# A graph layer pair on one core: edge lists read in 96-row transfers, the source list once; two lookup codes moved behind the last dense chunk; edge passes interleaved with the last late layers

## The chip, the core and the metric

The kernel runs on one core of a Trainium2 chip. The core has five engines with queues of their own: PE (TensorE), DVE (VectorE), ACT (ScalarE), POOL (GpSimd) and SP (SyncE, which here only issues DMAs). They meet through semaphores. The metric is the device time in microseconds, the median of several runs.

## What is computed

Two graph layers over 100,000 nodes with 64 features and 25,000 edges. The edges are sorted by target. The first layer is a normalised neighbour sum, the second a message network. Each is added to its input and followed by a layer norm:

```python
    def _L0_gnn_ref(x, edge_index):
        src, dst = edge_index[0], edge_index[1]
        deg = jnp.ones((N,), dtype=x.dtype).at[src].add(jnp.asarray(1.0, x.dtype))
        dinv = jax.lax.rsqrt(deg)
        w = dinv[src] * dinv[dst]
        y = jax.ops.segment_sum(w[:, None] * x[src], dst, num_segments=N)
        return y + (dinv * dinv)[:, None] * x

    def _L1_gnn_ref(node_vectors, edge_vectors, edge_indices, ...):
        node_i = node_vectors[edge_indices[:, 0]]
        node_j = node_vectors[edge_indices[:, 1]]
        h = _gelu(jnp.concatenate([node_i, node_j, edge_vectors], axis=1) @ W_m1 + b_m1)
        messages = _gelu(h @ W_m2 + b_m2)
        boxes = jax.ops.segment_sum(messages, edge_indices[:, 1], num_segments=...)
        c = _gelu(jnp.concatenate([node_vectors, boxes], axis=1) @ W_c1 + b_c1)
        return node_vectors + _gelu(c @ W_c2 + b_c2)

    x = _layernorm(x + _L0_gnn_ref(x, edge_index), axis=-1)
    x = _layernorm(x + _L1_gnn_ref(x, edge_attr_32, edge_index_t, ...), axis=-1)
```

## The kernel before

Nodes are cut into 49 chunks (`CH`) of 2048, 16 to a partition; the last chunk has 1696 nodes and so 106 partitions. Edges are cut into 49 chunks of 4 tiles of 128. Most nodes have no incoming edge, so the kernel computes every node as if it had none ("dense") and then corrects those that have ("edges"). The stages, with what drives them:

1. *Start.* The target list is read into `rwin`, the source list into `rsrc` (for the histogram of degrees) and once more into `rsorted` (for the index tables), all in `xT`, as 98 rows of 256 edges, of which 97 are full. SP issues the transfers of the target list (L394 to L400), ACT those of the source list (L482 to L487). VectorE tests whether the targets are sorted (L973, L975, the flag at L987); GpSimd would sort them otherwise, and says `s_sorted` when the lists can be used. From L1032 on VectorE makes the rows of indices, with a helper `place` for the position of a node in the degree table, once for targets and once for sources. PE transposes them (L731). Then comes the histogram: 196 tiles, one-hot columns by VectorE and ACT (L1025, L1026, L506, L509), matmuls by PE (L721).
2. *GpSimd's first gathers.* From the moment the indices are there, GpSimd gathers 8 tiles of node rows a chunk (L1463) and one tile of degrees (L1471), beside the stages 3 and 4.
3. *Dense.* A pipelined loop over 49 chunks. ACT issues the load of a chunk two chunks ahead (L477), VectorE normalises (L1146, L1160, L1176), ACT stores the result to `x1t` (L544). The first 31 chunks (`NOW`) go on through the layers on PE and ACT and are stored to the output (L551). The last 18 are "late": they are only stored, to `x1t` and to a copy `x1m` (L547), and go through the layers in stage 5. During the late chunks VectorE makes the tables of degrees (`table_parts`, `table_steps`).
4. *Sums pass.* For each edge chunk the degrees of its nodes are looked up. ACT makes the codes: `codes(c)` compares a row `l_row` with four thresholds and writes `zT` or `outb` in turn (L534). PE multiplies them with the table (`look`, L824), VectorE selects (L1207). Sources are looked up four chunks ahead of targets (`AHEAD`), so the codes are numbered from -4; codes -4 to -1 hold three tiles (384 columns), the others seven (896). The rows come from DRAM by SP's `rows_in` (look_t at L444, look_s at L447, the mask at L452), with two slots: a row transfer waits until ACT has made the code that used its slot (`q_hot`), and a code waits for its row (`q_row`) and, because it overwrites `zT` or `outb`, for the look two before (`q_look`). In the same pass VectorE sums over the edges of a target (L1265) and normalises, and GpSimd scatters the results into `x1t` (L1490).
5. *Late layers.* `dense_late` takes chunks 31 to 48 through the layers, pipelined with a skew of 4 on ACT, 2 on PE and 3 on VectorE. Beside them GpSimd gathers the source rows of the edges from `x1t` (L1502), all 49 chunks.
6. *Edge passes.* `messages` runs the message network over the 49 edge chunks, from the last to the first. It begins when ACT, PE and VectorE have all ended their late layers (`r_start`, three increments); SP waits for the same before it loads edge attributes and masks (`load_e`, L462, L467). GpSimd sends the results out (L1511) when all source gathers are issued.

The order on each engine is the order in which the code is written. In the dense loop of ACT the first two codes stand in the passes of chunks 41 and 42:

```python
                if c.n in (NOW + 10, NOW + 11):
                    codes(Chunk(2, -AHEAD // 2, c.n - NOW - 10))
```

## Time and profile before

| | us |
|---|---|
| median of 3 runs | 1473.85 |
| range of the runs | 1473.14 to 1475.58 |
| the profiled execution | 1476.55 |
| its span, first to last instruction | 1474.9 |
| busy: PE, DVE, ACT, POOL | 1084.3, 1163.6, 882.9, 1079.3 |
| granted TensorE clock, mean | 0.904 of full speed |

The span is that of one profiled execution; the times of the runs are taken without it. DMAs issued by an engine's queue are shown under SPq, ACTq or with POOL's instruction. Matmul ends are modelled. The stages overlap, so their lengths are read from the first and last rows of a line.

### The profile page before, as it was taken

How to read it: one execution, taken by the hardware profiler on the slowest of the kernel's cores; microseconds unless marked ns; L12 is line 12 of the kernel's file. 1: busy time of each engine (PE TensorE's matmuls, PEld its weight loads, DVE VectorE, ACT ScalarE, POOL GpSimd, SP SyncE). 2: the span in 40 equal slices, each digit the busy share in tenths (PEclk: the TensorE clock that was granted, in tenths of full speed). 3: DMA queues.
4: the chain of work that ended last, by engine and by line, in shares of the span. 5: the costliest groups of instructions: out<-in, count | busy, mean ns of one | idle time of the engine just before them, and what ended most of it. 6: DMA issues, size and time to landing. Idle time of an engine off the chain costs nothing.

```text
span 1474.9 us, 25154 instructions
## 1 busy us (share of the span) xinstructions
PE 1084.3 (74%) x6947; PEld 677.9 (46%) x6947; DVE 1163.6 (79%) x3897; ACT 882.9 (60%) x1782; POOL 1079.3 (73%) x1048
## 2 busy tenths in 40 slices
PE   3993777777771112888888885788857999999970
PEld 1221344434430102887878784344433555555540
DVE  5997899999998985899999997255653777777760
ACT  1992666666661123788888885566633666666640
POOL 3887777777777777777655655777777777777775
PEclk9995999999995555999999997699987999999995
DMA  6102456555667674633333320245334332322300
GB/s 167 32 20 50 151 193 189 173 177 189 192 192 258 223 237 134 144 64 73 74 72 74 73 71 30 66 137 153 109 98 99 80 79 77 77 75 70 73 25 7
DMA packets 118957, 165.06 MB, mean 112 GB/s; under 512 B 57286, under 2 KB 74603, under 8 KB 118751
## 3 DMA queue, kind: packets, MB, share of 16 engines
q10 hardware_dynamic: 32839, 99.32, 19.6%
q1 hardware_dynamic: 53068, 34.56, 11.3%
q0 software_dynamic: 32928, 29.73, 9.3%
q8 instruction: 54, 0.88, 0.3%
q14 instruction: 68, 0.56, 0.1%
HBM read 91.89 MB, written 77.51 MB: 115 GB/s over the span
## 4 chain that ended last, share of the span: by engine, by line
PE 30%; POOL 19%; issue 15%; DVE 13%; ACT 10%; DMA 10%; ACTq 0%; POOLq 0%; DVEq 0%; SPq 0%
POOL out_dram L1511 10%; POOL x_all L1502 9%; PE ps L824 8%; PE ps L792 6%; PE ps L721 6%; DMA x_all<-x1t,idx 4%; PE ps L798 4%; PE ps L776 4%; ACT zT L534 2%; PE ps L765 2%; DVE xT L1207 2%; ACT zT L582 2%; DMA x1m<-x_in 2%; ACT outb L534 2%; DVE v_e L1249 2%
## 5 line engine op out<-in xcount | busy, mean ns | idle before, releaser
L1463 POOL DMA_INDIRECT x_all<-in_x_dram,idx x392 | 426.6, 1088 | 140.6 <-issue 119.2
L1490 POOL DMA_INDIRECT x1t<-x_all,idx x196 | 193.1, 985 | 108.0 <-issue 107.1
L1511 POOL DMA_INDIRECT out_dram<-x_all,idx x196 | 203.7, 1039 | 59.7 <-issue 58.2
L1502 POOL DMA_INDIRECT x_all<-x1t,idx x196 | 201.0, 1025 | 61.4 <-issue 52.1
L824 PE MATMUL ps<-xT,zT 128*128 128x196 f16 x1400 | 131.4, 255 | 72.9 <-ACT zT L534 72.9
L792 PE MATMUL ps<-xT,wx_d 64*96 64x512 f32 x392 | 139.2, 645 | 42.3 <-ACT cT L571 26.6
L824 PEld LDWEIGHTS ps<-xT,zT 128*128 128x128 f16 x1400 | 123.8, 100 | 76.6 <-ACT zT L534 55.2
L824 PE MATMUL ps<-xT,outb 128*128 128x196 f16 x1344 | 123.6, 252 | 5.1 <-ACT outb L534 5.1
L824 PEld LDWEIGHTS ps<-xT,outb 128*128 128x128 f16 x1344 | 116.9, 99 | 7.8 <-ACT outb L534 5.5
L534 ACT ACTIVATE zT<-cT,step_r 128x896 f16<-128x896 f16 (+2 forms) x108 | 97.7, 974 | 36.8 <-PE ps L824 19.0
L577 ACT ACTIVATE sq<-x_in 128x1024 f32<-128x1024 f32 x49 | 51.5, 1051 | 106.5 <-DVE x_in L1160 106.5
L776 PE MATMUL ps<-centre,zT 128*128 128x128 f32 x784 | 100.3, 283 | 13.8 <-DVE outb L1183 9.6
L798 PE MATMUL ps<-cT,wc 96*64 96x512 f32 x392 | 105.2, 642 | 3.6 <-ACT cT L652 3.6
L765 PE MATMUL ps<-ident,x_in 128*128 128x128 f32 x392 | 57.1, 292 | 67.9 <-ACT zT L582 38.9
L534 ACT ACTIVATE outb<-cT,step_r 128x896 f16<-128x896 f16 (+2 forms) x104 | 93.8, 972 | 21.2 <-PE ps L824 18.0
L776 PEld LDWEIGHTS ps<-centre,zT 128*128 128x128 f32 x784 | 95.7, 199 | 15.8 <-issue 15.8
L765 PEld LDWEIGHTS ps<-ident,x_in 128*128 128x128 f32 x392 | 45.7, 149 | 111.0 <-DVE x_in L1176 62.3
L792 PEld LDWEIGHTS ps<-xT,wx_d 64*96 64x96 f32 x392 | 36.9, 163 | 107.8 <-issue 100.8
L721 PE MATMUL ps<-outb 128*128 128x392 bf16 x392 | 82.8, 341 | 1.9 <-DVE outb L1026 1.6
L1358 DVE TENSOR_TENSOR_SCAN x_in<-x_in,ps 64x512 f32<-64x512 f32 x49 | 62.9, 1284 | 23.9 <-PE ps L906 21.6
L571 ACT ACTIVATE cT<-ps,bc 96x512 f32<-96x512 f32 x124 | 77.8, 678 | 2.1 <-PE ps L792 2.0
L1207 DVE SCALAR_TENSOR_TENSOR xT<-iota_cf,lcol,ps 128x196 f32<-128x196 f16 x196 | 70.2, 415 | 8.0 <-PE ps L824 8.0
(184 smaller groups left out, 2557.1 us busy)
## 6 DMA issues: line engine op xcount, KB each, us to landing
x_in<-in_x_dram ACTq DMA_DIRECT2D x48, 512.0 KB, 4.2
x1t<-x_in ACTq DMA_DIRECT2D x48, 512.0 KB, 4.7
out_dram<-outb ACTq DMA_DIRECT2D x48, 512.0 KB
x_in<-next_t SPq DMA_DIRECT2D x49, 256.0 KB, 3.4
x1m<-x_in ACTq DMA_DIRECT2D x17, 512.0 KB, 4.4
x_in<-x1m ACTq DMA_DIRECT2D x17, 512.0 KB, 4.6
x_all<-in_x_dram,idx POOLq DMA_INDIRECT x392
cT<-look_t SPq DMA_DIRECT2D x49, 128.0 KB
```

What stands on the lines that cost most here:

```text
L534: ins = act.activation(l_hot[c.slot][:, i, looked(c)], l_row[:, c.slot, looked(c)], ACT.Sign, bias=step_r[:, i:i + 1])
L721: mm = pe.matmul(hist[:, b, :], ha[slot], hb[slot][:, b * half:(b + 1) * half], start=first, stop=last)
L765: mm = pe.transpose(ps_xT[:, i, (k % 4) * P:(k % 4 + 1) * P], x_in[:, n.slot, k * P:(k + 1) * P], ident[:, :])
L776: mm = pe.matmul(ps_z[s][:, k * P:(k + 1) * P], zT[:, s, k * P:(k + 1) * P], centre[:, :], start=True, stop=True)
L792: pe.matmul(ps[0:HC, 2 + half, :], wx_d[half * D:(half + 1) * D, :], xT[half * D:(half + 1) * D, s, i * 512:(i + 1) * 512], start=True, st ...
L798: mm = pe.matmul((ps_o2 if n.late() else ps_xT)[half * D:(half + 1) * D, i, :], wc2[0:HC, :], cT[0:HC, half * FREE + i * 512:half * FREE + ...
L824: mm = pe.matmul(ps_look[unit % 3][i], l_hot[b.slot][:, g, t * P:(t + 1) * P], steps[:, g, a, :], start=g == 0 and a == 0, stop=g == LQ - ...
L1207: ins = dve.scalar_tensor_tensor(l_sel[t], iota_cf[:, 0:LC], at_col[:, tile:tile + 1], ps_look[unit % 3][i], ALU.is_equal, ALU.mult, accum ...
L1463: pool.indirect_dma_start(x_e[:, c, t, h, :], None, x, at(c, h * TPC + t)).then_inc(g_x[c % 4], 16)
L1490: pool.indirect_dma_start(x1t, at(c, 2 * TPC + t), x_e[:, c, t, 1, :], None, bounds_check=N - 1, oob_is_err=False).then_inc(q_sc[c % 4], 16)
L1502: pool.indirect_dma_start(x_e[:, k, t, 0, :], None, x1t, at(k, t)).then_inc(r_ga[n % 4], 16)
L1511: pool.indirect_dma_start(out, at(k, 3 * TPC + t), x_e[:, k, t, 0, :], None, bounds_check=N - 1, oob_is_err=False).then_inc(r_sc[n % 4], 16)
```

## The change

- *Lists.* The target list's middle rows come in one transfer of 96 rows (95 and one single row before). The source list comes in three pieces, 96 rows, one row and the rest, and only once: `rsorted` is gone, `rsrc` stays as it was read (its temporary is now `rtm3`), and the index tables are made from it, with one more operation that limits the node number. ACT no longer waits for the second reading before the attribute copy.
- *Codes.* ACT's codes -4 and -3 stand in passes `CH` and `CH + 1` of the dense loop, those after the last chunk.
- *Passes.* `r_start` is gone. On ACT, PE and VectorE `late_then_edges` runs the late layers of chunks 31 to 48 and then the four passes that drain their pipeline in turn with the first four edge passes. Waits on single buffers take the place of the common one, and the edge attributes lie in `cT`, since `sq` is still in use.

```diff
+def late_then_edges(late, edges):
+
+    each_chunk(late, 4, 0, NOW)
+    for k in range(CH + 4):
+        if k < 4:
+            late(Chunk(4, (CH + k) // 4, (CH + k) % 4))
+        edges(Chunk(4, k // 4, k % 4))
...
-        rsorted = xT[0:ROWS, 1, 0:RE].bitcast(I32)
+        rtm3 = xT[0:ROWS, 1, 0:RE].bitcast(I32)
...
-        eattr = [sq[:, 1, i * TPC * DE:(i + 1) * TPC * DE] for i in range(4)]
+        eattr = [cT[:, i * TPC * DE:(i + 1) * TPC * DE] for i in range(4)]
...
-            sp.dma_start(rwin[1:ROWS - 2, :], bass.AP(dst.tensor, RE - 1, [[RE, ROWS - 3], [1, RE + 2]])).then_inc(s_win, 16)
             sp.wait_ge(s_edge, 3)
-            sp.dma_start(rwin[ROWS - 2:ROWS - 1, :],
-                         dst[edge - RE - 1:edge + 1].rearrange("(q e) -> q e", q=1)).then_inc(s_win, 16)
+            sp.dma_start(rwin[1:ROWS - 1, :], bass.AP(dst.tensor, RE - 1, [[RE, ROWS - 2], [1, RE + 2]])).then_inc(s_win, 16)
...
-            sp.wait_ge(r_start, 3)
+            sp.wait_ge(d_T, 2 * CH)
+            sp.wait_ge(d_o, CH)
...
             act.wait_ge(s_hfill, 1)
-            act.dma_start(rsrc[0:full, :], src[0:full * RE].rearrange("(q e) -> q e", e=RE)).then_inc(s_hsrc, 16)
+            act.dma_start(rsrc[0:full - 1, :], src[0:(full - 1) * RE].rearrange("(q e) -> q e", e=RE)).then_inc(s_hsrc, 16)
+            act.dma_start(rsrc[full - 1:full, :],
+                          src[(full - 1) * RE:full * RE].rearrange("(q e) -> q e", q=1)).then_inc(s_hsrc, 16)
             act.dma_start(rsrc[full:full + 1, 0:E - full * RE],
                           src[full * RE:E].rearrange("(q e) -> q e", q=1)).then_inc(s_hsrc, 16)
-            act.wait_ge(s_edge, 4)
-            act.dma_start(rsorted[0:full, :], src[0:full * RE].rearrange("(q e) -> q e", e=RE)).then_inc(s_rows, 16)
-            act.dma_start(rsorted[full:full + 1, 0:E - full * RE],
-                          src[full * RE:E].rearrange("(q e) -> q e", q=1)).then_inc(s_rows, 16)
-            act.wait_ge(s_rows, 32)
-            act.wait_ge(s_win, 64)
+            act.wait_ge(s_hsrc, 48)
+            act.wait_ge(s_win, 48)
...
-                if c.n in (NOW + 10, NOW + 11):
-                    codes(Chunk(2, -AHEAD // 2, c.n - NOW - 10))
+                if c.n in (CH, CH + 1):
+                    codes(Chunk(2, -AHEAD // 2, c.n - CH))
...
-            each_chunk(dense_late, 4, 4, NOW)
-            act.sem_inc(r_start, 1)
-            act.wait_ge(r_start, 3)
...
-            each_chunk(messages, 4, 4)
+            late_then_edges(dense_late, messages)
...
-            dve.wait_ge(s_rows, 32)
             here, prev, nxt = rwin[:, 1:RE + 1], rwin[:, 0:RE], rwin[:, 2:RE + 2]
...
-            dve.tensor_copy(rows[:, 0, :], rsorted)
+            dve.tensor_scalar(rows[:, 0, :], rsrc, float(N - 1), None, ALU.min)
...
-            place(rsorted, rscol, rlook[1], 11)
+            then(dve.tensor_scalar(rtmp, rsrc, float(N - 1), None, ALU.min), s_ri, 12)
+            place(rtmp, rscol, rlook[1], 12)
```

In the order of the changed kernel the line numbers are its own: L488 to L491 are the source list's transfers, L538 the codes (L534 before), L548 and L551 the stores to `x1t` and `x1m` (L544, L547), L581 the square (L577).

The start of ACT's queue, before and then now:

```order
L482 DMA xT<-in_src_dram 97x256
L483 DMA xT<-in_src_dram 1x168
L486 DMA xT<-in_src_dram 97x256
L487 DMA xT<-in_src_dram 1x168
L491 DMA attrs<-in_edge_attr_dram 64x12500
L494 DMA attrs<-mask 88x32
L477 DMA x_in<-in_x_dram 128x1024 x4
```

```order
L488 DMA xT<-in_src_dram 96x256
L489 DMA xT<-in_src_dram 1x256
L491 DMA xT<-in_src_dram 1x168
L495 DMA attrs<-in_edge_attr_dram 64x12500
L498 DMA attrs<-mask 88x32
L483 DMA x_in<-in_x_dram 128x1024 x4
```

The second pair of transfers of the list is gone, and the single row has a transfer of its own.

ACT's queue at the end of the dense loop, before and then now; 128x384 are codes -4 to -1, 128x896 the first full ones, and 106x1024 the stores of the last chunk:

```order
L577 ACTIVATE sq<-x_in 128x1024
L544 DMA x1t<-x_in 128x1024
L547 DMA x1m<-x_in 128x1024
L544 DMA x1t<-x_in 106x1024
L547 DMA x1m<-x_in 106x1024
L534 ACTIVATE zT<-cT,step_r 128x384 x4
L534 ACTIVATE outb<-cT,step_r 128x384 x4
L534 ACTIVATE zT<-cT,step_r 128x896 x4
L534 ACTIVATE outb<-cT,step_r 128x896 x4
```

```order
L581 ACTIVATE sq<-x_in 128x1024
L548 DMA x1t<-x_in 128x1024
L551 DMA x1m<-x_in 128x1024
L538 ACTIVATE zT<-cT,step_r 128x384 x4
L548 DMA x1t<-x_in 106x1024
L551 DMA x1m<-x_in 106x1024
L538 ACTIVATE outb<-cT,step_r 128x384 x4
L538 ACTIVATE zT<-cT,step_r 128x384 x4
L538 ACTIVATE outb<-cT,step_r 128x384 x4
L538 ACTIVATE zT<-cT,step_r 128x896 x4
L538 ACTIVATE outb<-cT,step_r 128x896 x4
```

All four short codes now stand in a row here, one of them ahead of the last store. Before, the first two stood eight passes earlier.

PE's queue where late layers and edge passes meet, before and then now; the 16 or 8 matmuls with `centre` belong to the last two late chunks, the rows with `x_all` open an edge pass:

```order
L798 MATMUL ps<-cT,wc 64x512 x4
L776 MATMUL ps<-centre,zT 128x128 x16
L905 MATMUL ps<-ident,x_all 128x128 x4
L906 MATMUL ps<-ident,sq 128x128
L878 MATMUL ps<-x_in,wm 80x512
```

```order
L801 MATMUL ps<-cT,wc 64x512 x4
L779 MATMUL ps<-centre,zT 128x128 x8
L911 MATMUL ps<-ident,x_all 128x128 x4
L912 MATMUL ps<-ident,cT 128x128
L779 MATMUL ps<-centre,zT 128x128 x8
L880 MATMUL ps<-x_in,wm 80x512
```

The first edge pass now opens ahead of the last late chunk's centring.

## Rows read from the trace of the kernel before

**Rows 1.** The page's chain that ended last, by line, shares of the span:

```profile
POOL out_dram L1511 10%; POOL x_all L1502 9%; PE ps L824 8%; PE ps L792 6%; PE ps L721 6%; DMA x_all<-x1t,idx 4%; PE ps L798 4%; PE ps L776 4%; ACT zT L534 2%; PE ps L765 2%; DVE xT L1207 2%; ACT zT L582 2%; DMA x1m<-x_in 2%; ACT outb L534 2%; DVE v_e L1249 2%
```

**Rows 2.** GpSimd's timeline: start us, length us, engine, line, operation [idle before <-releaser]:

```profile
941.69 0.99 POOL L1502 DMA_INDIRECT x_all<-x1t,idx  x1 [1.94 <-DMA x1t<-x_all,idx]
...
1202.38 1.02 POOL L1511 DMA_INDIRECT out_dram<-x_all,idx  x1 [0.31 <-issue]
...
1464.47 0.98 POOL L1511 DMA_INDIRECT out_dram<-x_all,idx  x1 [0.30 <-issue]
```

**Rows 3.** VectorE's line L1374; PE's timeline at the first edge pass:

```profile
L1374 DVE TENSOR_TENSOR x_all<-ps,sm x49: 424/424/425, 1142.4 to 1433.1; 128x256 f32<-128x256 f32 x49
...
1115.50 1.09 PE L905 MATMUL ps<-ident,x_all 128*128 128x128 f32 x4 [18.84 <-DMA sq<-attrs]
```

**Rows 4.** Stages: stretch; busy us (count) of PE, PEld, DVE, ACT, POOL; clock, DMA, GB/s:

```profile
620.00:900.00 280.00, 237.00 (x2640) 224.20 (x2638) 270.82 (x1590) 241.55 (x675) 181.09 (x185) 1.00 0.33 71
```

**Rows 5.** Timeline of the start, all engines:

```profile
1.76 0.58 ACTq L482 DMA_DIRECT2D xT<-in_src_dram  x1
...
2.05 0.25 SPq L400 DMA_DIRECT2D xT<-in_dst_dram  x1
...
3.29 4.29 ACTq L487 DMA_DIRECT2D xT<-in_src_dram  x1
...
6.12 0.42 DVE L973 TENSOR_TENSOR zT<-xT 98x256 f32<-98x256 int32 x1 [1.92 <-DMA xT<-in_dst_dram]
...
11.02 0.29 DVE L978 TENSOR_SCALAR xT<-xT 98x256 int32<-98x256 int32 x1 [4.01 <-DMA xT<-in_src_dram]
...
14.45 0.35 DVE L1017 COPY hcol<-ps 128x196 f32<-128x196 f32 x1
...
19.47 0.43 DVE L1032 TENSOR_TENSOR zT<-xT 98x256 f32<-98x256 int32 x1 [4.67 <-DMA xT<-in_src_dram]
...
21.47 0.29 DVE L1051 TENSOR_SCALAR xT<-xT 98x256 int32<-98x256 int32 x1
```

**Rows 6.** The chain in order of time, 480 to 640 us: start, length, what:

```profile
548.43 11.71 DMA x_in<-in_x_dram
```

**Rows 7.** Timelines of VectorE and ACT in the late part of the dense loop:

```profile
518.65 1.23 DVE L1176 SCALAR_TENSOR_TENSOR x_in<-drstd,x_in 128x1024 f32<-128x1024 f32 x1
...
519.17 1.12 ACT L534 ACTIVATE outb<-cT,step_r 128x384 f16<-128x384 f16 x2 [2.35 <-DMA x1m<-x_in]
519.91 0.33 ACTq L544 DMA_DIRECT2D x1t<-x_in  x1
```

**Rows 8.** Timelines of ACT, SyncE and PE where the sums pass starts:

```profile
567.40 0.45 ACTq L547 DMA_DIRECT2D x1m<-x_in  x1
...
571.06 2.13 ACT L534 ACTIVATE zT<-cT,step_r 128x384 f16<-128x384 f16 x4 [7.11 <-DVE x_in L1176]
...
582.93 3.84 ACT L534 ACTIVATE zT<-cT,step_r 128x896 f16<-128x896 f16 x4 [7.72 <-DMA cT<-look_s]
...
573.22 0.32 SPq L444 DMA_DIRECT2D cT<-look_t  x1
...
573.25 4.10 PE L824 MATMUL ps<-xT,zT 128*128 128x196 f16 x24 [47.79 <-ACT zT L534]
...
586.83 7.10 PE L824 MATMUL ps<-xT,zT 128*128 128x196 f16 x56 [6.76 <-ACT zT L534]
```

**Rows 9.** DMA issues: out<-in, queue, count, median us from issue to landing:

```profile
out_dram<-x_all,idx POOLq DMA_INDIRECT x196, 2.2
```

**Rows 10.** Timelines of VectorE and GpSimd: two places where a GpSimd instruction is long:

```profile
1062.56 1.23 DVE L1312 SCALAR_TENSOR_TENSOR zT<-xT,zT 128x1024 f32<-128x1024 f32 x1 [2.28 <-ACT zT L656]
...
1125.20 1.22 DVE L1368 TENSOR_TENSOR_SCAN x_in<-x_in,xT 64x512 f32<-64x512 f32 x1 [0.86 <-ACT xT L691]
...
1062.68 1.93 POOL L1502 DMA_INDIRECT x_all<-x1t,idx  x1 [0.30 <-issue]
...
1125.30 1.87 POOL L1502 DMA_INDIRECT x_all<-x1t,idx  x1 [0.30 <-issue]
```

More of the change, by code:

```diff
@@ L680, in messages @@
                     act.wait_ge(r_tm, c.n + 1)
+                    if c.n == 0:
+                        act.wait_ge(d_zT, CH)
                     if c.n >= 4:
@@ L877, in messages @@
                         pe.wait_ge(r_hg, m.n)
+                    else:
+                        pe.wait_ge(d_og, CH)
                     pe.matmul(ps_h, wm1[:, :], xin[m.slot], start=True, stop=False)
@@ L886, in messages @@
                         pe.wait_ge(r_out, z.n - 1)
+                    else:
+                        pe.wait_ge(d_out, CH)
                     for t in range(TPC):
@@ L903, in messages @@
                         pe.wait_ge(r_et, c.n)
+                    else:
+                        pe.wait_ge(d_Ts, 2 * CH)
                     for t in range(TPC):
@@ L915, in messages @@
                         pe.wait_ge(r_cg, g.n)
+                    else:
+                        pe.wait_ge(d_out, CH)
                     pe.matmul(ps_c, wc1[:, :], xin[g.slot], start=True, stop=True).then_inc(r_c, 1)
-            each_chunk(messages, 4, 4)
+            late_then_edges(dense_late, messages)
         @block.vector
@@ L956, in _ @@
             dve.memset(rsrc, OFF).then_inc(s_hfill, 1)
-            dve.memset(rsorted[last, :], 0).then_inc(s_edge, 1)
             dve.memset(sort_i[0:1, 0:1], -1).then_inc(s_guard, 1)
@@ L968, in _ @@
             then(dve.memset(centre[D:P, D:P], -1.0 / D), s_centre, 3)
[L971 to L972 removed]
+            dve.wait_ge(s_edge, 3)
+            dve.wait_ge(s_win, 48)
             dve.tensor_tensor(rows[:, 0, :], rwin[:, 1:RE + 1], rwin[:, 2:RE + 2], ALU.is_gt).then_inc(s_rank, 1)
@@ L980, in _ @@
             dve.wait_ge(s_rank, 3)
-            dve.tensor_scalar(rsrc, rsrc, 11, 4, ALU.arith_shift_right, ALU.logical_shift_left).then_inc(s_rank, 1)
+            dve.tensor_scalar(rtm3, rsrc, 11, 4, ALU.arith_shift_right, ALU.logical_shift_left).then_inc(s_rank, 1)
             dve.wait_ge(s_rank, 4)
-            dve.tensor_tensor(rows[:, 7, :], rsrc, rtm2, ALU.add).then_inc(s_hidx, 1)
+            dve.tensor_tensor(rows[:, 7, :], rtm3, rtm2, ALU.add).then_inc(s_hidx, 1)
             dve.tensor_copy(rows[:, 6, :], rtmp).then_inc(s_hidx, 1)
```

29 lines of the change are left out of this document (9 added, 20 removed).

## The prediction, made before the changed kernel ran

> **What bounds the kernel now.** I read the chain of work that ended last first [rows 1], then the queue of the engine at its end. The chain's two largest lines are GpSimd's: the results out (L1511) and the source gathers (L1502). The timeline of GpSimd [rows 2] shows them as one stretch: its first source gather starts at 941.69 us, released by the landing of the last scatter of the sums pass; the first result goes out at 1202.38 and the last at 1464.47. These are 392 instructions (196 of each kind), most of them 0.94 to 0.98 us long with 0.30 us between them. So from 941.69 on GpSimd alone sets the end, unless a result is not ready. It is: VectorE's last operation of an edge pass (L1374) starts first at 1142.4 and last at 1433.1 [rows 3]. GpSimd issues the last chunk's four results at 1464.47 - 3 x 1.29 = 1460.6, so the last one waits there for 1460.6 - 1433.5 = 27 us, the first for 1202.4 - 1142.8 = 60 us.
>
> What comes before 941.69 counts one for one. The table by stage says of the sums pass that VectorE is busy 270.82 of 280 us [rows 4], and GpSimd's last scatters only follow it. So the question is when the sums pass starts and whether it keeps its pace. Its start hangs on the end of the dense loop, and that on the histogram, and that on the lists read at the very start.
>
> **Part 1, the lists.** In the timeline of the start [rows 5] the first source list (97 rows, issued at 1.76 us) is there at 11.02, when L978 begins, and the second reading of the same list, whose last piece is issued at 3.29, only at 19.47, when L1032 begins. VectorE had ended L1017 at 14.45 + 0.35 = 14.80. The small pieces on SyncE's queue, the last issued at 2.05, were there at 6.12: 4.1 us. The first list thus lands 9.3 us after its issue and the second 8.4 us after the first, as if the two queued for the same hardware. Another slow one is the load of the last dense chunk, 106 rows, with 11.71 us [rows 6]. The Trainium skill (DMA: Bandwidth & Descriptors, the section on why a DMA increments its semaphore by 16) says that the number of DMA engines is the largest one up to 16 that divides the slow dimension: 1 for 97 rows, 2 for 106, 16 for 96. Both rows agree with it.
>
> After the change the source comes in three pieces on the same queue. With 0.58 us for an issue the third begins at 1.76 + 2 x 0.6 = 2.95. With the 4.1 us of the small pieces it is there at 7.0, 4.0 us before 11.02. The range is 5.4 (a 2.4 us landing) to 9.3 (a piece that takes as long as the last list did behind the first, less 2). L978 to L1017 follow in the same distance: 14.80 - 4.0 = 10.8. Then nothing waits for a second reading any more: L1032 starts at 10.85 in place of 19.47, **8.6 us earlier**. GpSimd's word that the list is sorted is the next in line. It comes from the same flag (L987) that VectorE branches on, and VectorE is past its branch by 14.45 at the latest, so I give it no cost; if it were 1 us later than VectorE's, 1 us of the gain would go. One operation is added ahead of the second `place`, of the kind of L1051: 0.29 us and a semaphore, **+0.33 us**, on the path, since VectorE's histogram operations stand behind it. The cast at L1034 turns into a minimum of the same price (L1034 and L1035 are twins), and a memset in the first 2 us goes: nothing. What is moved up with it is the attribute copy and the loads of the first chunks. They now run beside the first gathers, and nobody waits for them before the dense loop, 100 us later. Part 1 gives **-8.3 us**, between -5.9 and -9.9, and it is passed on to everything up to the sums pass.
>
> **Part 2, the first lookup codes.** Before, ScalarE makes codes -4 and -3 in the passes of chunks 41 and 42. Do they cost anything there? The second stands at 519.17 [rows 7]. VectorE's L1176, for which the store behind it waits, runs from 518.65 to 519.88, and that store is issued at 519.91, while the codes still run. So it is VectorE that sets the pace there, and taking the codes away gains nothing.
>
> In their new place, behind the last dense chunk, they stand in front of what is now the start of the sums pass. All times of this part are on the old clock [rows 8]. Code -4 comes behind the store at 567.40, so at 567.9 to 570.0. Code -3 comes behind the last store, 571.06 to 573.2, where code -2 is now. Each code frees a slot, and SyncE fills it for the code two further: the transfer for -2 was issued long ago before, and is now issued at 570.07. How long does it take? The pair for code 0 (look_t and look_s) was issued from 573.22 and was there at 582.93: 9.7 us, beside the two 106-row stores of the last chunk. A transfer that meets little takes 2.2 us [rows 9]; the rest, 7.5, I split over the two. One alone is then there at 570.07 + 2.2 + 3.8 = 576.0. PE's first look behind an idle stretch, 4.10 us long, is over by 574.2 and does not bind. So code -2 runs from 576.0 to 578.1, where it ran to 573.2. The pair for code 0 is issued at 578.1, and the stores are still in the way (if the load's 11.71 us is a measure for one such transfer, the two take till about 594). With the same 9.7 us it lands at 587.8 in place of 582.93. PE's look 0, which starts behind code 0 (586.83 before), the looks 1 and 2 right behind it, and VectorE's selections all follow. This is **+4.9 us**. Below: if a lone transfer takes 2.2 us, code -2 waits for the look until 574.2 and the sum is +3.1. Above: if it takes 9.7, code -2 begins at 579.8 and the sum is +8.7. I take the middle, since the row it is nearest to has twice the data beside the same stores. Whether the later start hurts the pace afterwards: from look 1 on the chain is PE's own, and nothing there is new.
>
> **Part 3, the interleaved passes.** Three engines no longer meet before the first edge pass, and SyncE's first attribute load no longer waits for the end of the late layers. PE idles 18.84 us there now, until that load lands [rows 3]; at most the 4.1 us of a small transfer of it would remain, so edge passes will start some 15 us earlier. All of that widens the margins of 27 and 60 us in front of GpSimd. It moves no GpSimd instruction. **0 us**. If that cover were gone it would be worth those 15 us.
>
> **Sum.** -8.6 + 0.3 + 4.9 + 0 = **-3.4 us**. The profiled execution took 1476.55 us with a span of 1474.9; it would take 1473.2. The median of the runs is 1473.85, 2.7 under the profiled one; with the same difference the forecast is **1470.5 us**. About 0.2% (2.95 us) is what a measurement of this kernel can tell from no change, so the forecast lies just past the edge, at 1470.9.
>
> **Rivals.**
> *The delay of part 2 is hidden.* If VectorE, which is only 97% busy in the sums pass, wins it back, -8.3 remains: 1465.5. For it: 9 us of idle time in 280. Against: the idle time is there in the cycle of three engines, not at its start.
> *The lone transfer takes as long as the pair.* +8.7 against -8.3: +0.4, 1474.3. For it: both meet the same stores.
> *The list is no earlier.* If the source still lands at 11.02, only the second reading is saved: 19.47 - 14.85 - 0.33 = 4.3, against 4.9: +0.6, 1474.5. For it: the whole-row copies to DRAM share the engines in those microseconds. Against: the small pieces took 4.1 us in the same time.
> *Slower: GpSimd stalls more often.* Some of GpSimd's instructions last about 0.95 us longer than their neighbours. One at 1062.68 lasts 1.93 while VectorE's L1312, which reads two SBUF operands, runs from 1062.56; one at 1125.30 lasts 1.87 beside L1368 (1125.20) [rows 10]. There is one for nearly every late chunk, but only some 14 for the 49 edge passes (counted in GpSimd's timeline from 1116 on): it depends on how the two beats fall. About 14 passes will be moved under other GpSimd instructions than before. If each of them stalls one, 14 x 0.93 = 13 us are added on the bound engine: 1483. It turns slower from 7 more stalls than now (3.4 + 2.95 over 0.93). The Trainium skill (SBUF — State Buffer) describes VectorE and GpSimd as sharing a port pair with an exclusive lock; the two pairs of rows look like that. Against it: the edge passes that did run under source gathers from 1140 to 1202 stalled none. The same mechanism can also remove stalls, at most the 14: 1457.
>
> **Chances.** Forecast as worked out (1468 to 1473): 0.50. Delay hidden: 0.13. Lone transfer as slow as the pair: 0.12. List no earlier: 0.07. More stalls: 0.08. Fewer stalls: 0.05. The remaining 0.05 is spread evenly over the signs. In the forecast's own case 0.30 lies below 1470.9. Faster: 0.30 + 0.13 + 0.05 + 0.02 = 0.50. Same: 0.20 + 0.12 + 0.07 + 0.02 = 0.41. Slower: 0.09. The range 1464.5 to 1476 leaves out the two stall cases and little else.
>
> **What would show it.** Part 1: L1032's successor starts near 10.9, with no wait for a source transfer. Part 2: on ScalarE four codes of 128x384 in a row behind the last dense chunk; the wait for look_s ahead of the first 128x896 code; PE's first 56-matmul look about 3.4 us before 586.83, so near 583.4. Part 3: edge passes start some 15 us earlier, and GpSimd's chain shows no wait for L1374's successor. GpSimd's first source gather near 938.3, and 523 us from there to its last result. The forecast is wrong if that stretch is not 523 us within 3 (stalls), if the first 56-matmul look starts at 578 or at 587 (part 2), or if VectorE waits for a transfer behind the branch (part 1).

## The result and the profile of the changed kernel

| | before | after |
|---|---|---|
| median, us | 1473.85 (5 runs, 1470.70 to 1477.07) | 1464.92 (5 runs, 1461.55 to 1466.39) |
| profiled execution, us | 1476.55, span 1474.9 | 1465.04, span 1463.0 |

The ratio is 0.9933, with a 95% interval from 0.9912 to 0.9955: 8.9 us faster. The forecast was 3.4 us faster, 1470.5. The measured time lies inside the range (1464.5 to 1476), at its lower end. The direction was right; the size was too small by more than half. The two profiled executions lie 11.5 us apart and not 8.9: the one of before is 2.7 us above its median, the one of after 0.1. The cuts of the span below are made in these two.

The page of the changed kernel, its chain that ended last (shares by line), answers to [rows 1]. It has the same shape:

```profile
POOL out_dram L1514 10%; POOL x_all L1505 9%; PE ps L827 8%; PE ps L795 6%; PE ps L724 6%; DMA x_all<-x1t,idx 4%; PE ps L801 4%; PE ps L779 4%; ACT zT L538 3%; PE ps L768 2%; DVE xT L1214 2%; ACT zT L586 2%; DVE v_e L1256 2%; ACT t_e L613 2%; ACT cT L575 1%
```

One entry of [rows 1] is gone: the stores of x1m, 2% before, are no longer in this row. That is a hint at a cost which the prediction had priced at nothing. GpSimd's timeline (start, length, engine, line, operation, idle before it) answers to [rows 2]:

```profile
929.69 0.99 POOL L1505 DMA_INDIRECT x_all<-x1t,idx  x1 [1.97 <-DMA x1t<-x_all,idx]
...
1191.87 1.02 POOL L1514 DMA_INDIRECT out_dram<-x_all,idx  x1 [0.30 <-issue]
...
1452.89 0.98 POOL L1514 DMA_INDIRECT out_dram<-x_all,idx  x1 [0.30 <-issue]
```

The first source gather stands at 929.69, 12.0 us before the old 941.69. From there to the last result it is 523.2 us, where it was 522.8. GpSimd still sets the end, and the whole gain was made before that gather. VectorE's last operation of an edge pass (L1374 is L1378 now) and PE's first matmul of the first edge pass, which answer to [rows 3]:

```profile
L1378 DVE TENSOR_TENSOR x_all<-ps,sm x49: 424/424/425, 1106.4 to 1397.1; 128x256 f32<-128x256 f32 x49
```

```profile
1076.62 0.63 PE L911 MATMUL ps<-ident,x_all 128*128 128x128 f32 x4 [1.29 <-issue]
```

The edge passes come 36.0 us earlier (1142.4 to 1106.4, 1433.1 to 1397.1), which is 24 us more than the common 12. The 18.84 us that PE waited for the attributes are 1.29 now. None of it reaches the end. The stage of the sums pass, 280 us taken 12 us earlier than in [rows 4] (busy us and counts of PE, PEld, DVE, ACT, POOL; clock, DMA, GB/s), keeps its pace: VectorE is busy 270.29 us with the same 1590 instructions.

```profile
608.00:888.00 280.00, 236.60 (x2634) 223.77 (x2633) 270.29 (x1590) 240.89 (x674) 182.45 (x187) 1.00 0.33 71
```

The start, from the timelines of ACT and VectorE, answers to [rows 5]:

```profile
2.76 0.23 ACTq L491 DMA_DIRECT2D xT<-in_src_dram  x1
...
4.23 0.44 DVE L980 TENSOR_TENSOR zT<-xT 98x256 f32<-98x256 int32 x1 [0.45 <-DMA xT<-in_dst_dram]
4.30 0.63 ACTq L495 DMA_DIRECT2D attrs<-in_edge_attr_dram  x1
...
5.04 0.28 DVE L985 TENSOR_SCALAR xT<-xT 98x256 int32<-98x256 int32 x1
...
8.45 0.35 DVE L1024 COPY hcol<-ps 128x196 f32<-128x196 f32 x1
...
8.84 0.43 DVE L1038 TENSOR_TENSOR zT<-xT 98x256 f32<-98x256 int32 x1
...
14.92 0.28 DVE L1069 TENSOR_SCALAR xT<-xT 98x256 int32<-98x256 int32 x1
```

L985 was L978, L1038 was L1032, and L980 is the test of the target list, L973 before. The source list is in use at 5.04 instead of 11.02, without a wait: ScalarE's L495, which waits for all pieces of both lists, goes out at 4.30, and L985 comes directly behind the test, which had waited for the target list until 4.23 (6.12 before). Further on L1038 follows the copy at 8.45 with no wait: 8.84 instead of 19.47, 10.6 us earlier. L1069 is the added operation.

The end of the dense loop and the start of the sums pass, from the timelines of ACT, SyncE and PE, answer to [rows 8]:

```profile
552.53 2.13 ACT L538 ACTIVATE zT<-cT,step_r 128x384 f16<-128x384 f16 x4 [4.08 <-issue]
...
559.47 2.13 ACT L538 ACTIVATE zT<-cT,step_r 128x384 f16<-128x384 f16 x4 [1.71 <-DMA cT<-look_s]
565.40 2.13 ACT L538 ACTIVATE outb<-cT,step_r 128x384 f16<-128x384 f16 x4 [3.80 <-DMA cT<-look_s]
...
561.63 0.32 SPq L449 DMA_DIRECT2D cT<-look_t  x1
```

The chain in order of time over the same stretch (start, length, what), and what came before it:

```profile
529.28 4.09 DMA x1m<-x_in
533.44 11.23 DMA x_in<-in_x_dram
...
554.69 4.76 DMA cT<-look_s
...
561.99 7.92 DMA cT<-look_s
...
573.82 7.61 PE ps L827 x56
```

Here is where the larger part of the error sits. The codes moved as the change says, and the look does wait for them, but PE's first 56-matmul look is at 573.82, not near the 583.4 of the forecast.

To see where the time went I cut the span at the same instructions in both traces. The pieces are: start to L1032; from there to the first one-hot of the histogram (L1025); the histogram up to L1083; the dense chunks by VectorE's centring (L1160 before), the last of which is chunk 48; from that to the first 128x896 code (code 0); to GpSimd's first source gather; to its last result. Between L1083 and the centring of chunk 0 lie 10.69 us in both; that stretch is left out of the table. All times in us, each the distance between two starts:

| stretch | before | after | change |
|---|---|---|---|
| start to L1032 | 19.47 | 8.84 | -10.63 |
| to the first one-hot | 9.91 | 10.66 | +0.75 |
| to L1083 | 83.77 | 82.78 | -0.99 |
| dense chunks 0 to 47 | 424.92 | 424.25 | -0.67 |
| chunk 47 to 48 | 12.88 | 8.92 | **-3.96** |
| chunk 48 to code 0 | 21.29 | 23.79 | **+2.50** |
| code 0 to the source gather | 358.76 | 359.76 | +1.00 |
| to the last result | 522.78 | 523.20 | +0.42 |

They add up to -11.58, the shift of the last result (1464.47 to 1452.89). Two rows carry the surprise: the list gave 9.9 net where 8.3 was forecast, and chunk 48 gained 4 us that the prediction did not know of.

The last load explains the gap in front of chunk 48. VectorE's first operation on that chunk waits for it, before and then now:

```profile
560.17 1.22 DVE L1146 TENSOR_REDUCE dsum<-x_in 128x16 f32<-128x1024 f32 x1 [5.95 <-DMA x_in<-in_x_dram]
```

```profile
544.69 1.22 DVE L1153 TENSOR_REDUCE dsum<-x_in 128x16 f32<-128x1024 f32 x1 [2.01 <-DMA x_in<-in_x_dram]
```

The stores in the chain of before from 500 to 600 us:

```profile
513.41 5.17 DMA x1m<-x_in
...
520.27 6.47 DMA x1m<-x_in
...
527.66 6.25 DMA x1m<-x_in
...
534.83 6.32 DMA x1m<-x_in
...
542.07 6.30 DMA x1m<-x_in
```

Each load waits on ScalarE's queue for the landing of the x1m store that used its slot. Before the first code (-4) that landing took 4.2 us (issued at 504.83, the load at 509.01); behind code -4 the stores land in 5.2 and then in 6.3 to 6.5 us until the end. The code does not make a store go out late: the one behind it goes out 8.6 us after the store before it, and not 6.85, in the kernels with late codes as well, since VectorE has a step of the table to make there. It is the landing that grows. In all seven traces with late codes that are kept, the next load goes out 4.0 to 4.3 us behind each of these stores. So in the kernel before the last load (106 rows, [rows 6]) is issued at 548.43, only 0.33 us ahead of chunk 47's centring at 548.76. After the change it is issued at 533.44, 3.78 us ahead of 537.22. That lead and the load's own length (11.7 against 11.2) make the 3.96.

### The profile page after: what moved, and what is told of

Same layout as the page of the kernel before. It is cut to its first block, busy times and chain, and to the rows that moved or that the text cites. A ratio compares the mean times of both kernels' runs of the same rounds, so it can differ in the third digit from the quotient of the medians.

```text
span 1463.0 us, 25153 instructions
## 1 busy us (share of the span) xinstructions
PE 1074.2 (73%) x6947; PEld 671.3 (46%) x6947; DVE 1163.8 (80%) x3897; ACT 882.0 (60%) x1782; POOL 1080.3 (74%) x1048
## 4 chain that ended last, share of the span: by engine, by line
PE 31%; POOL 20%; issue 15%; DVE 15%; ACT 11%; DMA 8%; POOLq 0%; ACTq 0%; DVEq 0%; SPq 0%
POOL out_dram L1514 10%; POOL x_all L1505 9%; PE ps L827 8%; PE ps L795 6%; PE ps L724 6%; DMA x_all<-x1t,idx 4%; PE ps L801 4%; PE ps L779 4%; ACT zT L538 3%; PE ps L768 2%; DVE xT L1214 2%; ACT zT L586 2%; DVE v_e L1256 2%; ACT t_e L613 2%; ACT cT L575 1%
## 5 line engine op out<-in xcount | busy, mean ns | idle before, releaser
L581 ACT ACTIVATE sq<-x_in 128x1024 f32<-128x1024 f32 x49 | 51.5, 1050 | 109.1 <-DVE x_in L1167 109.1
L538 ACT ACTIVATE zT<-cT,step_r 128x896 f16<-128x896 f16 (+2 forms) x108 | 97.7, 974 | 30.0 <-PE ps L827 21.8
L538 ACT ACTIVATE outb<-cT,step_r 128x896 f16<-128x896 f16 (+2 forms) x104 | 93.8, 972 | 24.6 <-PE ps L827 18.4
L779 PE MATMUL ps<-centre,zT 128*128 128x128 f32 x784 | 98.4, 280 | 11.7 <-DVE outb L1190 9.6
L779 PEld LDWEIGHTS ps<-centre,zT 128*128 128x128 f32 x784 | 94.0, 196 | 13.8 <-issue 13.8
L1177 DVE TENSOR_REDUCE dsum<-sq 128x16 f32<-128x1024 f32 x49 | 59.8, 1220 | 19.5 <-ACT sq L581 17.0
```

Source lines behind the costliest of these rows:

```text
L538: ins = act.activation(l_hot[c.slot][:, i, looked(c)], l_row[:, c.slot, looked(c)], ACT.Sign, bias=step_r[:, i:i + 1])
L779: mm = pe.matmul(ps_z[s][:, k * P:(k + 1) * P], zT[:, s, k * P:(k + 1) * P], centre[:, :], start=True, stop=True)
```

## The experiments

The theory after the result was: part 1 is worth some 10 us; with the codes in passes 41 and 42 the last load comes late (4 us); the codes' new place costs 2 to 3 us; part 3 nothing. In what follows "gap" is chunk 47 to chunk 48 and "lead-in" is chunk 48 to code 0. Medians are compared with runs of the kernel before on the same chip: 1470.42 for the first four kernels, 1471.47 for the second four, 1473.28 for `twice96`.

**Part 2 alone, on the kernel before.**

```diff
-                if c.n in (NOW + 10, NOW + 11):
-                    codes(Chunk(2, -AHEAD // 2, c.n - NOW - 10))
+                if c.n in (CH, CH + 1):
+                    codes(Chunk(2, -AHEAD // 2, c.n - CH))
```

> The kernel before with part 2 alone: codes -4 and -3 behind the last dense chunk. Three spans are read: A, between VectorE's centring (L1160) of chunks 47 and 48 (12.88 us in the kernel before, 8.92 in the changed one); B, from there to PE's first look of 56 matmuls (25.19 and 27.68); C, from there to GpSimd's first source gather (354.9 and 355.9). New theory: the two early codes cost 4 us through the row transfers that they set off, so A falls to 9 here too, B rises to 27.7, the whole gains about 0.5 to 1.5 us. Rival, the theory of the prediction: the early codes cost nothing and the gain of A belongs to something in part 1 or to chance; then A stays at 12.9, B rises, and the whole loses 2.5 to 3.5 us.

Measured: 1472.51, ratio 1.0006 (0.9983 to 1.0029): no change that can be told. Its profiled execution shows two effects against each other: the gap is 9.05, the lead-in 23.38, together 32.4, where the kernel before has 12.88 and 21.29, together 34.2, in its first trace. (In its two later traces, at the end of this section, it has 33.2 and 31.0, so the net of the two can have either sign.) From the chain of its trace:

```profile
539.12 4.04 DMA x1m<-x_in
543.23 11.41 DMA x_in<-in_x_dram
...
564.70 4.76 DMA cT<-look_s
```

The store lands in 4.0 us, the load leaves early, and the lone transfer for code -2 takes 4.8 us, as in the changed kernel.

**The changed kernel with its codes back in passes 41 and 42** (the reverse of the diff above).

> The changed kernel with codes -4 and -3 put back into the passes of chunks 41 and 42, so parts 1 and 3 alone. New theory: A is 12.9, B 25.2, C 354.9 again; the whole is 0.5 to 1.5 us slower than the changed kernel, some 10.5 to 11.5 us below the kernel before in the profile. Rival (the prediction: part 2 only costs): A stays at 8.9, B falls to 25.2, and this is 2.5 to 3.5 us faster than the changed kernel.

Measured: 1462.33, ratio 0.9944 (0.9918 to 0.9971). The gap is 9.69, not 12.9, and the lead-in 20.63. The chain:

```profile
533.93 4.63 DMA x1m<-x_in
538.62 11.45 DMA x_in<-in_x_dram
```

The next load goes out 5.0 and 5.2 us behind the first two stores after code -4 and only 4.7 us behind the last one, and so most of the gap is gone although the codes are where they were. Gap and lead-in together are 30.3, against 32.7 in the changed kernel. So with the new lists the codes' new place costs some 2.4 us. In the medians it cannot be seen (ratios 0.9944 and 0.9933). I had expected a gap of 12.9; the early codes alone do not cost 4 us, and half of my new theory fell here.

**The changed kernel without the interleaving.** The semaphore `r_start` is back, and dense_late is drained ahead of the edge passes on each engine:

```diff
-            late_then_edges(dense_late, messages)
+            each_chunk(dense_late, 4, 4, NOW)
+            act.sem_inc(r_start, 1)
+            act.wait_ge(r_start, 3)
...
+            each_chunk(messages, 4, 4)
```

> The changed kernel without part 3: late layers first on all three engines, then the common wait, then the edge passes. Theory: GpSimd sets the end, so the time is that of the changed kernel within 0.5 us in the profile, though the first edge pass starts some 24 us later. Rival (the earlier edge passes are worth something to GpSimd or at the end): 3 us or more slower than the changed kernel, up to 24.

Measured: 1462.33, ratio 0.9934 (0.9905 to 0.9963), the same as the whole change. PE waits again at the first edge pass, and GpSimd's stretch (first gather at 930.98) is 523.55 us:

```profile
1103.45 1.08 PE L919 MATMUL ps<-ident,x_all 128*128 128x128 f32 x4 [18.85 <-DMA cT<-attrs]
```

```profile
930.98 0.99 POOL L1517 DMA_INDIRECT x_all<-x1t,idx  x1 [1.97 <-DMA x1t<-x_all,idx]
```

The 18.85 us of PE are worth nothing to the end. Part 3 is 0, as forecast.

**The source list in one piece of 97 rows, still read once.**

```diff
-            act.dma_start(rsrc[0:full - 1, :], src[0:(full - 1) * RE].rearrange("(q e) -> q e", e=RE)).then_inc(s_hsrc, 16)
-            act.dma_start(rsrc[full - 1:full, :],
-                          src[(full - 1) * RE:full * RE].rearrange("(q e) -> q e", q=1)).then_inc(s_hsrc, 16)
+            act.dma_start(rsrc[0:full, :], src[0:full * RE].rearrange("(q e) -> q e", e=RE)).then_inc(s_hsrc, 16)
...
-            act.wait_ge(s_hsrc, 48)
+            act.wait_ge(s_hsrc, 32)
```

> The changed kernel with its source list, still read once, in one transfer of 97 rows and the rest. Theory (97 rows go through one DMA engine, 96 through sixteen): the first use of the list on VectorE starts 3 to 6 us later than its 5.04 us and everything follows: 3 to 6 us slower. Rival (all of the gain comes from reading the list only once, since the two readings queued behind each other): the first use stays within 1 us of 5.04, and the time too.

Measured: 1471.57, ratio 0.9991 (0.9966 to 1.0017). In the medians one row more in a transfer takes nearly the whole gain back; in the traces it is 7.0 us of it (the last result goes out at 1459.91, in the changed kernel at 1452.89), more than the 3 to 6 that I expected. From its timeline of the start:

```profile
6.01 0.42 DVE L978 TENSOR_TENSOR zT<-xT 98x256 f32<-98x256 int32 x1 [2.23 <-DMA xT<-in_dst_dram]
...
11.79 0.29 DVE L983 TENSOR_SCALAR xT<-xT 98x256 int32<-98x256 int32 x1 [4.90 <-DMA xT<-in_src_dram]
15.60 0.43 DVE L1036 TENSOR_TENSOR zT<-xT 98x256 f32<-98x256 int32 x1
```

The list is in use at 11.79 instead of 5.04: 6.75 us for the cut at row 96. The target list, whose own pieces are those of the changed kernel, comes at 6.01 again instead of 4.23: the 97-row transfer slows the small ones beside it by 1.8 us. The Trainium skill (DMA: Bandwidth & Descriptors, the section on why a DMA increments its semaphore by 16) takes as the number of DMA engines the largest one up to 16 that divides the slow dimension, 1 for 97 rows and 16 for 96. The two times fit that; they do not show the number of engines.

**The second reading put back, in 96-row pieces.** Three more transfers into a buffer of their own, with waits on each engine that reads it:

```diff
+            act.wait_ge(s_edge, 4)
+            act.dma_start(rsorted[0:full - 1, :], src[0:(full - 1) * RE].rearrange("(q e) -> q e", e=RE)).then_inc(s_rows, 16)
+            act.dma_start(rsorted[full - 1:full, :],
+                          src[(full - 1) * RE:full * RE].rearrange("(q e) -> q e", q=1)).then_inc(s_rows, 16)
+            act.dma_start(rsorted[full:full + 1, 0:E - full * RE],
+                          src[full * RE:E].rearrange("(q e) -> q e", q=1)).then_inc(s_rows, 16)
+            act.wait_ge(s_rows, 48)
...
-            dve.tensor_scalar(rows[:, 0, :], rsrc, float(N - 1), None, ALU.min)
+            dve.tensor_scalar(rows[:, 0, :], rsorted, float(N - 1), None, ALU.min)
```

> The changed kernel with the source list read twice, as before, but both times in pieces of 96 rows, one row and the rest. Theory (it is the 97 rows on one engine that made both readings long, not their number): the second reading lands by 8 us, before VectorE asks for it at 8.84, so the time is that of the changed kernel within 1 us. Rival (the second reading costs by itself): the operation behind it starts 2 us or more later than 8.84, and the whole is 2 us or more slower.

Measured: 1463.09, ratio 0.9944 (0.9926 to 0.9963). Its timeline shows the last piece of the second reading and the operation that used to wait for it:

```profile
3.71 0.36 ACTq L499 DMA_DIRECT2D xT<-in_src_dram  x1
...
8.95 0.42 DVE L1049 TENSOR_TENSOR zT<-xT 98x256 f32<-98x256 int32 x1
```

L1049 (L1038 of the changed kernel) starts at 8.95 against 8.84, without a wait. The margin is small: ScalarE's next transfer, which waits for all lists, goes out at 8.47. Reading the list twice costs nothing that shows once it is cut at 96 rows. Reading it once, but in 97 rows, gives L1036 at 15.60 against the old 19.47. So the cut alone brings the whole of part 1, and once it is there, dropping the second reading adds nothing.

**Row transfers held back.** Late codes free their slots late, so SyncE's transfers for codes -2 and later no longer run in passes 42 to 47. This kernel is the changed one with the transfers of codes -4 and -3 moved into passes 41 and 43:

```diff
+                if c.n == -4:
+                    sp.wait_ge(d_s1, NOW + 11)
+                if c.n == -3:
+                    sp.wait_ge(d_xc, NOW + 13)
```

> The changed kernel; only SyncE's first two row transfers (for codes -4 and -3, 96 KB each) are held back until the passes of chunks 41 and 42, where the kernel before issued those for codes -2 and -1. The codes themselves stay behind the last dense chunk. Theory: it is these transfers that push ScalarE's store-and-load chain into a slower rhythm: A (centring of chunk 47 to 48) rises from 8.92 to 12 to 13 us and the whole gets 3 to 4 us slower. Rival (it is the eight activations on ScalarE): A stays at 8.9 and the time does not move.

Measured: 1462.26, ratio 0.9950 (0.9930 to 0.9969). The gap is 9.02: transfers in those passes do not make it longer. The theory that they did fell.

**Early codes, with the transfer for code -2 held until the last chunk is centred.** `codes_back` and

```diff
+                if c.n == -2:
+                    sp.wait_ge(d_xc, CH)
```

> The changed kernel with the codes -4 and -3 back in the passes of chunks 41 and 42, but SyncE holds the row transfers for codes -2 and -1 until the last dense chunk is centred. Theory (transfers): A stays at 8.9, and since codes -2 and -1 find their rows in time B falls to 25.2 or less: 2.5 to 3.5 us faster than the changed kernel. Rival (activations): A is 12.9, B 25.2, 0.5 to 1.5 us slower than the changed kernel.

Measured: 1461.26, ratio 0.9937 (0.9914 to 0.9959); gap 9.35, lead-in 20.76. `codes_back` has 9.69 and 20.63. Holding the rows back brings nothing that can be told. I had expected the gap at 8.9 if the transfers were the cause and at 12.9 if the codes were; it is neither.

**The 106-row transfers cut too.** The load of the last chunk and its two stores go as 96 + 10 rows, with the waits counted up:

```diff
+        def pieces(c, t):
+
+            if isinstance(c, int) and c == CH - 1:
+                cut = c * NCH + 96 * J
+                return [(t[c * NCH:cut, :].rearrange("(p j) d -> p (j d)", j=J), slice(0, 96)),
+                        (t[cut:N, :].rearrange("(p j) d -> p (j d)", j=J), slice(96, LASTP))]
+            return [(t[bass.ds(c * NCH, NCH), :].rearrange("(p j) d -> p (j d)", j=J), slice(0, P))]
...
-                src_ap, parts = x_chunk(c.n, x)
-                act.dma_start(x_in[0:parts, c.slot, :], src_ap).then_inc(d_x[c.slot], 16)
+                for src_ap, at in pieces(c.n, x):
+                    act.dma_start(x_in[at, c.slot, :], src_ap).then_inc(d_x[c.slot], 16)
```

> The changed kernel with the load and the two stores of the last chunk (106 rows) each cut into 96 and 10 rows. Theory (106 rows go through two DMA engines, 96 through sixteen): the load takes 4 to 6 us in place of 11.23, so A falls from 8.92 to 6.85, the pace of VectorE; the row transfers beside the stores take 4 to 6 us less, so B falls from 27.68 to 20 to 24: 5 to 9 us faster than the changed kernel. Rival (these transfers are slow because of the traffic around them): A and B stay, the time too.

Measured: 1456.95, ratio 0.9906 (0.9878 to 0.9933). VectorE's centring of chunks 47 and 48, and ScalarE's code 0:

```profile
535.38 1.22 DVE L1175 SCALAR_TENSOR_TENSOR x_in<-dsum,x_in 128x1024 f32<-128x1024 f32 x1
542.23 1.22 DVE L1175 SCALAR_TENSOR_TENSOR x_in<-dsum,x_in 128x1024 f32<-128x1024 f32 x1
```

```profile
563.17 3.83 ACT L546 ACTIVATE zT<-cT,step_r 128x896 f16<-128x896 f16 x4 [2.52 <-DMA cT<-look_s]
```

Chunk 48 now keeps the beat of the passes ahead of it, 6.85 us. The gap is over. The lead-in is 20.9 in place of 23.8: look_s for code 0 took 4.74 us in this kernel's chain, where it took 7.92. To PE's first 56-matmul look it is 24.8 us (27.68 in the changed kernel), a little more than the 20 to 24 that I expected. The rival, that these transfers are slow through the traffic around them, fell. What queue q10, which carries their 4 KB rows, moved in two stretches of 3 us (packets, MB, share of 16 engines' time), first in the changed kernel from 540 to 543 us, where the 106-row load is alone in it, then here from 533.5 to 536.5, where the cut load and two 128-row stores are:

```profile
q10 hardware_dynamic: 35, 0.14, 11.6%
```

```profile
q10 hardware_dynamic: 260, 0.90, 86.4%
```

11.6% of 16 engines is 1.9 engines at work for 106 rows; in the other stretch it is 13.8. The last chunk's load and stores together were worth some 5 us; `late_transfers`, on the same chip, has the median 1462.26.

**The same with the codes back in passes 41 and 42 and the row transfer held.**

```diff
+                if c.n == -2:
+                    sp.wait_ge(d_xc, CH)
...
-                if c.n in (CH, CH + 1):
-                    codes(Chunk(2, -AHEAD // 2, c.n - CH))
+                if c.n in (NOW + 10, NOW + 11):
+                    codes(Chunk(2, -AHEAD // 2, c.n - NOW - 10))
```

> Both of the last two edits at once: last chunk in 96 and 10 rows, codes -4 and -3 early, row transfers for -2 and -1 held until the last dense chunk is centred. If the two savings add: 8 to 12 us faster than the changed kernel. If the short transfers already take away what made the codes late, no more than 1 us better than the split alone.

Measured: 1451.89 (1451.21 to 1452.65), ratio 0.9862 (0.9841 to 0.9884), the fastest of all: 19.6 us under the kernel before on the same chip. Code 0, with chunk 48 at 541.91:

```profile
560.32 3.84 ACT L548 ACTIVATE zT<-cT,step_r 128x896 f16<-128x896 f16 x4 [3.67 <-DMA cT<-look_s]
```

The gap stays 6.85 with early codes, and the lead-in falls to 18.4. I had expected 8 to 12 us under the changed kernel if the savings add; `late_transfers`, for the changed kernel on the same chip, is 10.4 above. Once the last load is cut, nothing speaks for the change's part 2: against `split106` the early codes, together with the held transfer, save 2.5 us of lead-in, about half of the 5.1 between the medians; the other half lies in stretches that the edit does not touch (1.0 up to the source gather and 0.8 behind it, in the two traces).

**The kernel before, run twice more, and `codes_back` once more**, to see how far one profile can be trusted.

> The kernel before once more, for its profile. The first profile had A, the distance between the centrings of chunks 47 and 48, at 12.88 us, and two kernels with the same early codes had 9.69 and 9.35; five with late codes had 8.85 to 9.13. If 12.88 belongs to the kernel before, it comes again. If it is a state that ScalarE's store-and-load chain falls into in some executions, A is anywhere from 9.3 to 12.9, but not below 9.3.

> A second repetition of the kernel before, with the same expectation as the first: A again 12.88 if it is a property of the kernel; anywhere from 9.3 to 12.9 if it is a state of the chain. The histogram and the first dense chunks are read too: between kernels with the same code there they differed by up to 6 and 8 us, and two profiles of one kernel should then differ as much.

> The changed kernel with codes -4 and -3 in the passes of chunks 41 and 42, once more, for its profile. A was 9.69. State of the chain: 9.3 to 12.9. Property of the kernel: 9.69 within 0.1. The distance B' from the centring of chunk 48 to the first code of 896 columns was 20.63; it should be 20.5 to 21.5 again, against 23.4 to 23.9 with late codes.

Measured: gaps of 12.57 and 10.26 for the kernel before (12.88 in its first trace), 9.34 for `codes_back_2`; lead-ins 20.6, 20.8 and 20.6. The times of one execution each were 1482.91, 1473.75 and 1463.24.

## Why the prediction was right and wrong

The bound was right. The last result follows GpSimd's first source gather by 523.2 us, and neither earlier edge passes nor GpSimd's longer instructions moved that. The rivals by which GpSimd stalls more often, or less, did not come: of its source gathers 18 were over 1.15 us long before and 19 after, of its results 14 and 11. The lone transfer was quicker than the pair (4.8 against 8.3 us), and the list was earlier, so those two rivals fell as well. Part 3 was right in the time, 0, and too small in the distance (24 us earlier, not 15), which costs nothing.

**Part 1: the mechanism was right, a term was too small.** The step "With the 4.1 us of the small pieces it is there at 7.0" failed. The third piece was issued at 2.76 and was there by 4.30, at most 1.5 us later. The small pieces of [rows 5] that I took as a price had themselves gone out beside the 97-row transfers, which are gone now (`one97` puts one back, and the target list is late again, 6.01); so a duration measured beside the thing that is removed was used for a kernel without it. The same price was hidden in the target list, which I had not priced at all. Its test stands ahead of L978 and ran from 6.12 to 7.00 before, so nothing below 7.0 was to be had unless that list came earlier too. It did, at 4.23, and with it the list was in use at 5.04, where I had named 5.4 as the lower end. From L985 to L1024 the distance is 3.41 us (3.43 before), and L1038 follows with no wait: 10.6 instead of 8.6. The added operation was priced at +0.33 and the stretch grew by 0.75: 0.31 for L1069, and the rest in two operations of the same stretch that ran longer than before. The net is -9.9, not -8.3. I also put 4.6 of the 8.6 us (19.47 to 14.85) on not reading the list a second time; `twice96` shows that this reading costs nothing when it is cut at 96 rows.

**Part 2: two steps failed.** The first is "taking the codes away gains nothing". I had read one pass, where the store is issued when VectorE is done [rows 7], and asked only whether that store is late. The question was what follows: the next load waits for the store's landing, the landings grew from 4.2 to 5.2 us and then to 6.3 to 6.5 in the later passes, and the load of the last chunk, which has no slack since it takes 11.7 us, was late. That was in the trace before: 12.88 us from chunk 47 to 48, where the passes ahead of it have 6.85, with VectorE's wait for that load. I had the load's row in hand [rows 6] and used it only to show what a bad row count does. The gap shrank by 4.0 us in the two traces; how much of that belongs to the codes is not settled, as the end of this section says.

The second is the placement, +4.9: it measured +2.5 from chunk 48 to code 0. (Over all the traces with an uncut last load this lead-in is 20.6 to 21.3 us with early codes and 23.4 to 24.2 with late ones, so some 3 us.) Each link was sized too long. Code -4 stands 6.4 us behind chunk 48, as worked out; the lone transfer landed 4.8 us after its issue (5.9 taken), so code -2 began 13.3 us behind chunk 48 and not 14.4; the pair for code 0 was issued at 561.63 and there at 569.93, 8.3 us and not 9.7. The two links are the missing 2.4: 1.0 and 1.4. Why the pair was quicker is not shown. It met the same two stores; but before, SyncE issued the next pair 2.0 us behind it (575.24), and now 5.9 us behind (567.56). With both stores cut, in `split106`, the same pair's look_s took 4.74 us in the chain, against 7.92, so 3.2 us of it came from the uncut stores.

The sum by rows: -9.9 for -8.3, -4.0 for 0, +2.5 for +4.9, which makes 8.0 of the 8.2 us between the forecast shift and the measured one in the traces (-3.4 and -11.6). The remaining -0.2 is made of the four stretches that the change does not touch, between -0.99 and +1.00 each.

The rival "the delay of part 2 is hidden" gave 1465.5, almost the time measured. That nearness is luck. Its mechanism is not what happened: VectorE did not win the delay back, the 2.5 us stand at code 0 and are passed on to GpSimd's gather. Larger gains elsewhere stood against them.

What stays open: why the landing of the x1m stores grows behind an early code. It does in all seven traces with early codes (the next load goes out 4.6 to 5.2 us behind the first such store) and in none of the seven with late codes (4.3 at most). Why it stays up is open as well: two of the three traces of the kernel before end at 6.4 and 6.7 us, the third at 5.6, those with the new lists at 4.7 or less. All three traces of the kernel before have a gap over 10 us, all three with early codes and new lists have 9.3 to 9.7, and all six with late codes and an uncut last load have 8.8 to 9.2. With the new lists the early codes thus lengthen the gap by 0.2 to 0.8 us, in the kernel before by 1.2 to 3.8 (`codes_only` has 9.05). Neither the row transfers nor their holding explains it; the codes themselves and PE's two looks behind them were not taken apart. Part 2 by itself on the kernel before moved the median by no more than can be told, so the 4 us are shown for this pair of traces, and not as a steady gain.

## What to carry to other kernels

Look at the row count of every plain transfer that something waits for: 96 + 1 rows instead of 97, or 96 + 10 instead of 106, brought 6.8 us at the start and some 5 us at the end of the dense loop, for one more issue each. When you price a step by a duration from the trace, ask what shared the queues when it was measured and whether that is still there after the change. And when something moves off an engine that issues transfers, follow the slot through store and next load to the last one in the row, not only through the pass in which it ran. Take the profile of the kernel before more than once before you explain a stretch of it: here one gap was 12.88, 12.57 and 10.26 us.

## What the runs showed of the hardware

The same code does not take the same time in each execution. The spans of three executions of the kernel before were 1474.9, 1481.2 and 1472.1 us. The first eight dense chunks took 74.7, 79.2 and 74.7 us in them, and 70.6 in the kernel with part 2 alone, which does not differ there. The stages of three executions whose first chunk starts within 2 us of another (123.8, 124.3 and 125.7 us) show it in the granted clock, the figure behind the busy times. The kernel before:

```profile
110.00:130.00 20.00, 3.11 (x16) 0.82 (x14) 17.83 (x27) 3.41 (x8) 15.43 (x16) 0.67 0.32 43
130.00:150.00 20.00, 13.27 (x36) 5.49 (x36) 14.03 (x31) 9.30 (x12) 15.71 (x15) 0.50 0.33 86
150.00:170.00 20.00, 15.69 (x82) 8.08 (x80) 15.06 (x28) 13.06 (x18) 15.45 (x15) 0.97 0.50 144
```

The same kernel in its second execution:

```profile
130.00:150.00 20.00, 12.86 (x34) 5.49 (x36) 14.33 (x31) 9.30 (x12) 15.43 (x16) 0.50 0.32 80
150.00:170.00 20.00, 16.83 (x56) 7.61 (x52) 10.74 (x21) 10.25 (x15) 15.43 (x16) 0.66 0.36 100
```

The kernel before with part 2 alone:

```profile
130.00:150.00 20.00, 10.25 (x39) 4.60 (x40) 15.79 (x34) 10.57 (x15) 15.43 (x16) 0.76 0.34 103
150.00:170.00 20.00, 15.69 (x83) 8.20 (x82) 16.57 (x31) 13.78 (x20) 15.43 (x16) 1.00 0.42 128
```

From 90 to 110 us, in the histogram, the granted clock was 1.00 in all three. Behind the histogram PE has little to do (3.11 us of 20), and its clock falls from 2.4 to 1.2 GHz. When it is back at 2.4 GHz differs: in the first execution between 150 and 170 us (0.50, then 0.97), in the second later (0.50, then 0.66), in the third execution earlier (0.76, then 1.00). The chunks took 74.7, 79.2 and 70.6 us in that order. What sets the moment is not shown by these runs. The eight chunks make 4.5 of the 6.3 us by which the second execution of the kernel before has the longer span (1481.2 against 1474.9). The histogram (82.8 to 88.6 us) and the stretch from code 0 to the source gather (354.7 to 360.5) varied as well; their causes were not looked for. This is why the stretches between two instructions that an edit touches say more of an edit of 3 us than the medians do, as long as more than one trace is read.
